# Separate semaphores for Wo, x's own rows and the router's constants in a fused attention and expert block

## What was changed

Wo is issued ahead of the core's rows of x, and each has a semaphore of its own. TensorE's product with Wo waits for Wo alone, VectorE's sum waits for the rows of x alone. The three constants of the router stay on the old semaphore, which TensorE and VectorE now wait for at the router's first product and its first reduction.

```diff
+        wo_loaded, own_loaded = sem("wo_loaded"), sem("own_loaded")
-        LATE = 16 * 5
+        LATE = 16 * 3
...
                 sp.wait_ge(m_loaded[2], 16)
-                sp.dma_start(x_own[:], xo.rearrange("(j p) d -> p j d", p=P)).then_inc(late_loaded, 16)
-                sp.dma_start(wo[:], Wo.rearrange("(c p) n -> p c n", p=P)).then_inc(late_loaded, 16)
+                sp.dma_start(wo[:], Wo.rearrange("(c p) n -> p c n", p=P)).then_inc(wo_loaded, 16)
+                sp.dma_start(x_own[:], xo.rearrange("(j p) d -> p j d", p=P)).then_inc(own_loaded, 16)
                 sp.dma_start(gate[:], gateT.rearrange("(c p) n -> p c n", p=P)).then_inc(late_loaded, 16)
                 sp.dma_start(iota[:], iota_d).then_inc(late_loaded, 16)
                 sp.dma_start(rankw[:], rankw_d).then_inc(late_loaded, 16)
...
                     if step == 3:
                         pe.wait_ge(aT_ready, nth(j))
-                        pe.wait_ge(late_loaded, LATE)
+                        pe.wait_ge(wo_loaded, 16)
...
                         if step == "logits":
                             pe.wait_ge(x1T_ready, SLOTS)
+                            pe.wait_ge(late_loaded, LATE)
...
                     if step == 3:
                         dve.wait_ge(*banked("finish", j, 3))
-                        dve.wait_ge(late_loaded, LATE)
+                        dve.wait_ge(own_loaded, 16)
...
                     dve.wait_ge(*banked("route", "logits"))
+                    dve.wait_ge(late_loaded, LATE)
```

## The computation

```python
# x: 4 x 1024 x 256; 16 heads of 16 with one shared K and V head; 32 experts of width 96
attn = softmax(causal(x @ Wq @ (x @ Wk).T * scale)) @ (x @ Wv)
x = layernorm(x + attn @ Wo)
p = softmax(x @ gate_weight.T)             # router, top 8
combine = reroute(p, similarity)           # the last 4 of the 8 go to a chosen expert that is similar enough
y = sum(combine[:, e] * (silu(x @ Wg[e].T) * (x @ Wu[e].T)) @ Wd[e].T for e in range(32))
out = layernorm(x + y)
```

## The kernel as it stood

| what | value |
|---|---|
| time, median of 3 runs (lowest to highest) | 230.53 us (230.22 to 231.28) |
| the profiled execution: its time, its span on the slowest core | 230.79 us, 229.1 us |
| busy on the slowest core: TensorE, VectorE, ScalarE, GpSimd | 210.5, 150.0, 102.9, 94.7 us |
| chain that ended last: TensorE, DMA, VectorE, issue | 72%, 10%, 6%, 5% |
| the transfer of rankw in that chain | 2% |

### One profiled run, no edit

How to read it: one execution, slowest core, us unless ns; L and a number is a source line. 1 busy time by engine, 2 the same in 40 slices (tenths; PEclk the granted TensorE clock), 3 DMA queues, 4 the chain that set the end, 5 groups by cost and what they waited for, 6 DMA issues and landing times.

```text
span 229.1 us, 5912 instructions; the slowest of 8 cores (224.1 to 229.1 us)
## 1 busy us (share of the span) xinstructions
PE 210.5 (92%) x1728; PEld 157.4 (69%) x1728; DVE 150.0 (65%) x310; ACT 102.9 (45%) x199; POOL 94.7 (41%) x152
## 2 busy tenths in 40 slices
PE   6896999899999989999999998899999999999980
PEld 4664645465554535668989976668778888999970
DVE  0066898978987787221465962998655456887855
ACT  2162034856873847776233554233333224655310
POOL 0375222567758671100000578938042422456302
PEclk9998799999997999999999999999999999999998
DMA  5599604832223306420000063042200002010002
GB/s 91 159 132 145 74 2 143 244 110 64 84 74 99 111 4 103 120 93 3 3 3 0 3 153 123 14 128 69 70 3 0 1 0 65 16 64 0 0 3 93
DMA packets 8550, 15.26 MB, mean 67 GB/s; under 512 B 2253, under 2 KB 5453, under 8 KB 8520
## 3 DMA queue, kind: packets, MB, share of 16 engines
q1 hardware_dynamic: 6376, 8.44, 15.1%
q0 software_dynamic: 2000, 6.05, 12.0%
q10 hardware_dynamic: 144, 0.38, 0.6%
HBM read 13.53 MB, written 0.52 MB: 61 GB/s over the span
## 4 chain that ended last, share of the span: by engine, by line
PE 72%; DMA 10%; DVE 6%; issue 5%; POOL 4%; SPq 1%; POOLq 0%; DVEq 0%; ACT 0%; ACTq 0%
PE ring L662 21%; PE scored L662 17%; PE ring L543 9%; PE pv L592 7%; PE scored L568 6%; DMA xt<-in_xT 3%; DMA qs<-qp 3%; DMA rankw<-in_rankw 2%; POOL prod L1172 2%; PE ring L547 2%; PE misc L631 1%; PE misc L693 1%; PE pv L693 1%; PE misc L518 1%; DMA qs<-mrow 1%
## 5 line engine op out<-in xcount | busy, mean ns | idle before, releaser
L662 PE MATMUL scored<-xr,wg 128*128 128x512 f32 (+1 forms) x264 | 52.7, 348 | 2.4 <-DVE ga L1031 2.4
L887 DVE TENSOR_REDUCE mx<-ring 128x1 f32<-128x512 f32 (+1 forms) x80 | 51.0, 680 | 5.9 <-PE ring L547 3.9
L768 ACT ACTIVATE pr<-scored 128x512 f32<-128x512 f32 x72 | 39.2, 605 | 27.1 <-PE scored L570 13.4
L662 PEld LDWEIGHTS scored<-xr,wg 128*128 128x128 f32 x264 | 41.1, 188 | 9.7 <-issue 4.2
L1156 POOL TENSOR_TENSOR wg<-stage,wg 128x256 fp32r<-128x256 f32 x48 | 34.8, 755 | 16.5 <-ACT wg L822 16.5
L662 PE MATMUL ring<-wd,hr 128*128 128x256 f32 x288 | 39.5, 295 | 0.0
L662 PEld LDWEIGHTS ring<-wd,hr 128*128 128x128 f32 x288 | 37.3, 190 | 0.8 <-issue 0.2
L543 PE MATMUL ring<-ks,qs 104*128 104x512 bf16 (+1 forms) x96 | 31.7, 360 | 4.7 <-issue 1.6
L814 ACT CAST hr<-hf 128x512 fp32r<-128x512 f32 x24 | 14.9, 620 | 30.8 <-DVE hf L1045 23.5
L808 ACT ACTIVATE th<-scored 128x512 f32<-128x512 f32 (+1 forms) x29 | 14.6, 503 | 28.1 <-PE scored L662 22.8
L1031 DVE SCALAR_TENSOR_TENSOR ga<-th,scored 128x512 f32<-128x512 f32 (+1 forms) x29 | 16.3, 561 | 14.4 <-ACT th L808 14.2
(11 more groups left out here) (168 smaller groups left out, 242.7 us busy)
## 6 DMA issues: line engine op xcount, KB each, us to landing
stage<-in_guT POOLq DMA_DIRECT2D x8, 384.0 KB, 3.8
stage<-in_guT SPq DMA_DIRECT2D x8, 384.0 KB, 3.5
stage<-in_dT SPq DMA_DIRECT2D x5, 384.0 KB, 3.1
stage<-in_dT POOLq DMA_DIRECT2D x3, 384.0 KB, 3.8
xt<-in_xT SPq DMA_DIRECT2D x2, 512.0 KB, 7.9
qs<-qp SPq DMA_DIRECT2D x12, 64.0 KB, 6.9
qs<-qp POOLq DMA_DIRECT2D x12, 64.0 KB, 7.1
sel<-in_sel POOLq DMA_DIRECT2D x1, 576.0 KB, 5.7
```

Source lines behind the costliest of these rows:

```text
L662: last = nc.tensor.matmul(dst, lhs(a, c), rhs(b, c), start=(first and i == 0), stop=(stop and i == len(pairs) - 1))
L768: nc.scalar.activation(pr[x % NPR][:], scored[x % RB][:], ACT.Exp, scale=SCALE).then_inc(exp_done, 1)
L887: nc.vector.tensor_reduce(dst, bank[:, 0:len(unit) * keys].rearrange("p (n k) -> p n k", k=keys), AX.X, ALU.max).then_inc(ring_free, 1)
```

## Forecast, written ahead of the run

The prediction took the slowest core, core 4 with its low clock, to bound the kernel: 230.53 - 0.82 us of wait = 229.7 us, with more back where core 3 or 0 ends last; forecast 229.4 us, range 228.2 to 230.9.

## Timing with the edit

Run time went down by 1.0%.

| | kernel before | changed kernel |
|---|---|---|
| time, median of 5 executions | 230.40 us (230.03 to 231.28) | 227.84 us (lowest 227.32) |
| ratio to before, 95% interval | | 0.990 (0.9864 to 0.9936) |
| profiled execution: time, longest span | 230.79 us, 229.1 us (core 4) | 228.51 us, 225.9 us (cores 0 and 7) |
| spans of the eight cores in it | 224.1 to 229.1 us | 224.4 to 225.9 us |
| lowest mean granted clock of a core in it | 0.978 | 0.989 |

The change saves 2.56 us, 1.1%.

What follows compares the result with a forecast made beforehand.

Steps and rivals of the forecast that it cites:

- what waits, and that the wait is on the path: Attention, first product with Wo: waits for rankw, not Wo; TensorE idle 0.82 us, VectorE 1.10 us; the whole 0.8 us goes.
- x's rows second are early enough: Attention, VectorE's sum: x_own, issued behind Wo, lands by about 45 us, before the sum reads it; no new wait.
- Core 4 is slowest for another reason, its lower clock of 0.978, and that stays: it gains 0.8 us: Whole kernel, slowest core: core 4's low clock stays, so only its own 0.8 us, perhaps a little more, is gained.
- the term of the sum: TensorE's idle time before the first product with Wo, 0.82 us, taken off 230.53 us to give 229.7 us.
- four cores with the wait: Table of cores, wait before the product with Wo: 0 to 2.5 us, longest on core 3; its four cores have the longest spans.
- The other side: Shifted idle times cost core 4 clock in one more stretch, 1.8 us, giving 231.2 us; slower by over 0.5%: chance 0.09.

## Looking back

### Why the prediction was wrong, and where it was right

**The main cause.** One wait for five transfers held TensorE until the last of them had landed: rankw, a constant of 2 KB for the router, which the product behind the wait does not read. The hold lasted up to 2.81 us, on whichever core rankw landed late; in two of three profiled executions with this wait the core that it held longest ended last, and so set the time. The semaphores end that: with them alone (x's rows still ahead of Wo) the kernel took 228.26 us, ratio 0.993 to the kernel before; with the order alone (still one wait for all five) it took 230.06 us, ratio 1.001. The whole change took 227.84 us against 230.40.

**Right: what waits, and that the wait is on the path.** The prediction said that the product with Wo waited for rankw and not for Wo, that TensorE and VectorE stood idle together there, and that the wait would go entirely. In the changed kernel's profiled execution no core waits before the product. Sixteen products of 0.11 us put at the same place of the changed kernel cost 1.5 us by the medians, so most of an idle time there is paid.

**Right, by a thin margin: x's rows second are early enough.** The prediction expected them at about 45 us, some 5.6 us behind their issue (45 - 39.41), and the sum at about 46.5 us. They took 5.2 to 7.2 us. On core 0 they landed at 43.8 us and the sum began at 44.27; on core 4 0.3 us were left.

**Wrong: "Core 4 is slowest for another reason, its lower clock of 0.978, and that stays: it gains 0.8 us".** For that one execution the reading was right: core 4 had clocks of 0.83 at 20 to 30 us and 0.91 at 60 to 80 us. But the step took the slowest core of one execution for the slowest core of the kernel, and its 0.82 us was the term of the sum. In 53 executions of the kernel before, core 4 alone was the longest in 2 and core 3 in 11; the longest core had a clock under 0.985 in 10. So the term had to come from the cores that are held longest. The first profile already showed 2.5 us on core 3; a second execution had 2.81 us on core 3, which ended last in it with 228.7 us, while core 4 waited 0.24 us and ended at 224.6. Over these executions and four of the changed kernel the median of the longest span went from 228.4 us to 225.95 us, by 2.45 us, about what the time gained. The median of all cores went only from 226.1 to 225.25 us: most of the gain is the end of a spread between cores, on average 4.2 us before and 1.6 us after. That 2.5 us, put in place of 0.82, would have come so close to the measured 2.56 us is partly luck: on core 3 of the second execution the wait and a fall of the clock behind it together cost 4.2 us, and four cores of the changed kernel lose 0.6 to 0.9 us on the way to the router, where a new wait stands. The prediction also counted four cores with the wait, those with the four longest spans; the table has a fifth, core 1, with 0.2 us and the shortest span.

**Not foreseen: the clock falls behind the wait.** The prediction took the granted clock as something apart from the wait. In three profiled executions with the one wait (two of the kernel before, one with the order alone), five cores waited 1.9 us or more; on three of them (waits of 1.92, 1.98 and 2.81 us) the clock fell to 0.50, the lower of its two levels, right behind it for some 3 us, on two (2.35 and 2.54 us) it did not. None of the 14 shorter waits, up to 1.73 us, had a fall behind it. Where the clock fell, the way from the product with Wo to the router took 73.0 to 73.2 us instead of 71.5 to 71.7. In three profiled executions with the separate semaphores (the change, the semaphores alone, and the change with the fourth chain's row of maxima issued earlier) no core lost clock there. The Trainium skill, in "TensorE: Matmul & The Clock Gate", section "Part 1: The HAM clock gate", says that the gate that follows TensorE's activity has only a half and a full rate. The trace agrees, with 0.50 as the lowest level behind these waits and 1.00 where the clock did not fall. The Trainium skill says there too that the number of products that run slow differs between runs of one kernel, and puts that down to how the gate stands at the kernel's start. The trace shows the like in mid-kernel, with three of five long waits followed by a fall.

The end of these falls may be a good part of the gain. In the three executions with the one wait the cores without a fall ended at 227.2 us at the latest, and the three with a fall behind the wait at 227.6, 227.8 and 228.7 us (core 4 of the first profile, at 229.1 us, lost clock elsewhere); the longest span has a median of 228.4 us, so in the typical execution the longest core is likely to have had a fall too. This is argued from spans and not shown. With the wait filled by products the clock stayed at 1.00 there on all eight cores, but the time, 228.96 us against 229.77 with a ratio of 0.995 to 1.001, does not tell what the falls are worth in the median. That share stays open.

**Not foreseen: a wait that rankw had covered.** Behind the same queue the fourth chain's row of maxima comes too late on four of eight cores of the changed kernel, by 0.34 to 0.70 us. Issuing it ahead of four small copies of the router's similarity table, which go first in the queue, gave 227.71 us, with 0.990 the same ratio to the kernel before as the change itself: no gain that the times show.

**The other side** that the prediction feared, a further loss of clock from shifted idle times (231.2 us), did not come: the cores in four executions of the changed kernel have mean clocks of 0.987 to 0.996.

### What to carry to other kernels

A wait on a shared counter lasts until its last transfer has landed, also where the reader needs only one of them: give what is read at different times a semaphore each, and look for this in the chain as a transfer that the waiting line doesn't read. On several cores, price such a wait by the longest that any core shows (here 2.5 us, for a gain of 2.56), not by that of the core that happened to end last in the profiled execution (0.8 us). If a core's low clock is to be a standing cause, see it in a second execution first.

### What the runs showed of the hardware

In a second profiled execution of the kernel before, the issue instruction of a 16 KB transfer (iota, a constant of the router) held the queue for 0.47 to 0.69 us on four cores and for 1.27 to 1.55 us on the other four; rankw, with 2 KB, landed 4.1 to 5.6 us after its issue. The four cores with the long issue (1, 3, 5 and 6) are the four with the waits of 1.5 us or more, and x's rows took 5.3 to 5.6 us there against 3.9 to 4.1 us on the other four. What delays the transfers on these cores was not tried.

TensorE at half its clock after an idle time as short as 1.92 us, and at the full clock after one of 2.54 us, was not expected either: the length of that idle time alone does not tell whether the clock falls.
